# Shifted attention scores for a pair of heads in one matmul, with queries and keys stored in the order the buffers hold them

### Which function is being tuned?

```python
q = interfere(layernorm(x) @ Wq.T + bq)       # [32, 16, 128, 16, 4]
k = interfere(ctx @ Wk.T + bk)
v = interfere(ctx @ Wv.T + bv)
scores  = einsum('bhqdm,bhkdm->bhqkm', q, k) / sqrt(16)
weights = softmax(scores, axis=3)              # over keys
att = einsum('bhqkm,bhkdm->bhqdm', weights, v) @ Wo.T + bo
x = x + tanh(g_xattn) * att
h = layernorm(x)
s = softmax(h @ router_weight.T + router_bias) # top 8 of 64 kept as w
x = x + tanh(g_ffn) * (h * sum(w) + w @ expert_bias)
```

### What was edited?

The shifted scores now hold the keys of a pair of heads as the stationary side (96 rows, and two rows of ones below) and stream block-diagonal queries, 256 columns for two heads, with the high and low part of the maxima in two rows below. So each side exists in two forms: `qs`/`kbd` for the scores and `ks`/`qbd` for the shifted scores, each with two buffers in place of four, and both are loaded. Queries and keys are stored in DRAM with the three parts in the row order of the buffers (one part twice), so that a load is rows of 4 KB in three transfers; the projections store them with 24 transfers per half group in place of 2. Both rows of maxima are placed from SyncE's queue.

```diff
 # projection_stage, stores
-                    for st, out in ((st_hi[h], out_hi), (st_lo[h], out_lo)):
-                        sp.dma_start(out[bass.ds(g * tiles, tiles), :, h * BANK:(h + 1) * BANK].rearrange("b p n -> p b n"),
-                                     st[:, :, :, :].rearrange("p b c t -> p b (c t)")).then_inc(stored[h], 16)
+                    for e in range(HE):
+                        rows = slice(e * DK, (e + 1) * DK)
+                        for j, part in enumerate(slots):
+                            st = (st_hi, st_lo)[part][h]
+                            sp.dma_start(out_q[h, bass.ds(g * tiles, tiles), :, e % 2, j, :,
+                                               (e // 2) * QC * P:(e // 2 + 1) * QC * P].rearrange("b n d x -> d (b n) x"),
+                                         st[rows, :, :, :].rearrange("d b (n c) t -> d (b n) (c t)", c=QC)).then_inc(stored[h], 16)
...
 # attention_output_stage, buffers
-        qp = [sb(f"qp{n}", [QR, PAIRS, QC, P], F32R) for n in range(NQ)]
-        kbd = [sb(f"kbd{n}", [QR, 2, PAIRS, QC, P], F32R) for n in range(NQ)]
+        qs = [sb(f"qs{n}", [SR, PAIRS, QC, P], F32R) for n in range(2)]
+        kbd = [sb(f"kbd{n}", [SR, 2, PAIRS, QC, P], F32R) for n in range(2)]
+        ks = [sb(f"ks{n}", [QR, PAIRS, QC, P], F32R) for n in range(2)]
+        qbd = [sb(f"qbd{n}", [QR, 2, PAIRS, QC, P], F32R) for n in range(2)]
...
 # loads
-            def load_quarter(b, n):
...
-                wait(sp, shifted, (b - 1) * UB + (n + 1) * UQ)
...
+            def load_sides(stationary, masked, held, moved, done):
+
+                sp.dma_start(stationary[0:SR, :, :, :].bitcast(F32).rearrange("r q c t -> r (q c t)"),
+                             held.rearrange("a j d x -> (a j d) x")).then_inc(done, 16)
+                for a in range(2):
+                    r = a * SR // 2
+                    sp.dma_start(masked[r:r + SR // 2, a, :, :, :].bitcast(F32).rearrange("r q c t -> r (q c t)"),
+                                 moved[a].rearrange("j d x -> (j d) x")).then_inc(done, 16)
+
+            def load_for_scores(b, n):
...
+                wait(sp, scored, b * UB + (n - 1) * UQ)
+                load_sides(qs[n % 2], kbd[n % 2], q3[n // 2, b, n % 2], k3[n // 2, b, n % 2], s_in[n % 2])
+
+            def load_for_shifted(b, n):
...
+                wait(sp, shifted, b * UB + (n - 1) * UQ)
+                load_sides(ks[n % 2], qbd[n % 2], k3[n // 2, b, n % 2], q3[n // 2, b, n % 2], t_in[n % 2])
...
 # batch: order on SyncE, per quarter n
-                        load_quarter(b, n)
+                        load_for_scores(b, n)
...
+                    before = n < 1
+                    if not (isinstance(b, int) and not 0 <= b - before < B):
+                        load_for_shifted(b - before, (n - 1) % NQ)
...
 # shift
-                for h in range(UH):
-                    q, a = half * (UH // 2) + h // 2, h % 2
-                    last = nc.tensor.matmul(pT[u % 2][:, h, :], kbd[n][:, a, q, c, :], qp[n][:, q, c, :],
+                for j in range(UH // 2):
+                    q = half * (UH // 2) + j
+                    last = nc.tensor.matmul(pT[u % 2][:, 2 * j:2 * j + 2, :], ks[n % 2][:, q, c, :], qbd[n % 2][:, :, q, c, :],
                                             start=True, stop=True)
                 last.then_inc(shifted, 1)
```

More of the change, by code:

```diff
@@ L32 @@
 COUPLING = 0.1
+QC = 2
+NQ = KC // QC
+Q_SLOTS, K_SLOTS = (0, 1, 0), (0, 0, 1)
 PASSES = ((0, 0), (0, 1), (1, 0))
@@ L123, in _, with projection_stage @@
             dve.wait_ge(gates_ready, 1)
-def projection_stage(nc, k, tag, src, group, normalise, scale, w_t, b_t, out_hi, out_lo, w_n=None, b_n=None, out_n=None):
+def projection_stage(nc, k, tag, src, group, normalise, scale, w_t, b_t, out_q, slots, w_n=None, b_n=None, out_n=None):
     tiles = group // P
@@ L138, in projection_stage @@
     OB = 4
+    STORES = HE * len(slots)
     XR = tiles
@@ L237, in _ @@
             for h in range(halves):
-                sp.wait_ge(stored[h], 32 * groups)
+                sp.wait_ge(stored[h], 16 * STORES * groups)
             if natural:
@@ L278, in result_hi @@
                 if c % CH == 0:
-                    wait(act, stored[h], g * 32)
+                    wait(act, stored[h], g * 16 * STORES)
                 act.wait_ge(result, g * outs + c + 1)
@@ L584, in _, with attention_output_stage @@
             last.then_inc(r_turned, 1)
-def attention_output_stage(nc, k, q_hi, q_lo, k_hi, k_lo, v, x, out):
+def attention_output_stage(nc, k, q3, k3, v, x, out):
     UB = 2 * KC
     UH = HE // 2
-    QC = 2
-    NQ = KC // QC
     UQ = UB // NQ
     SR = 3 * PR
-    QR = SR + 4
+    QR = SR + 2
     VW = 32
     VC = DK + 1
-    HALF = PAIRS * QC
-    MOVES = 4
-    LOADS = 9
+    MOVES = 2
+    LOADS = 3
     RING = 8
@@ L697, in attention_output_stage @@
         zeroed, ones_set, strips_cleared = sem("zeroed"), sem("ones_set"), sem("strips_cleared")
-        qk_in = [sem(f"qk_in{n}") for n in range(NQ)]
-        m_in = [sem(f"m_in{n}") for n in range(NQ)]
+        s_in = [sem(f"s_in{n}") for n in range(2)]
+        t_in = [sem(f"t_in{n}") for n in range(2)]
+        m_in = [sem(f"m_in{n}") for n in range(2)]
         v_in = sem("v_in")
@@ L757, in _ @@
         def _(sp):
-            def load_quarter(b, n):
-                if isinstance(b, int) and b == 0:
-                    sp.wait_ge(zeroed, n + 1)
-                wait(sp, shifted, (b - 1) * UB + (n + 1) * UQ)
[L762 to L770, removed]
@@ L772, in place_maxima @@
-            def place_maxima(b, n):
[L774 to L778, removed]
+            def load_sides(stationary, masked, held, moved, done):
[5 more added lines that the diff above has]
+                                 moved[a].rearrange("j d x -> (j d) x")).then_inc(done, 16)
@@ new lines, in load_for_scores @@
+            def load_for_scores(b, n):
+                if isinstance(b, int) and b == 0 and n < 2:
+                    sp.wait_ge(zeroed, n + 1)
+                wait(sp, scored, b * UB + (n - 1) * UQ)
+                load_sides(qs[n % 2], kbd[n % 2], q3[n // 2, b, n % 2], k3[n // 2, b, n % 2], s_in[n % 2])
+            def load_for_shifted(b, n):
+                if isinstance(b, int) and b == 0 and n < 2:
+                    sp.wait_ge(zeroed, n + 3)
+                wait(sp, shifted, b * UB + (n - 1) * UQ)
+                load_sides(ks[n % 2], qbd[n % 2], k3[n // 2, b, n % 2], q3[n // 2, b, n % 2], t_in[n % 2])
@@ L780, in load_x @@
+            def place_maxima(b, n):
+                for part, ready in enumerate((m_hi, m_lo)):
+                    sp.wait_ge(ready, b * NQ + n + 1)
+                    r = SR + part
+                    sp.dma_start(qbd[n % 2][r:r + 1, :, :, :, :].bitcast(F32).rearrange("r a q c t -> r (a q c t)"),
+                                 mT[n % 2][part][:, :].bitcast(F32)).then_inc(m_in[n % 2], 16)
             def load_x(b, s):
@@ L819, in score @@
                 if u % UQ == 0:
-                    pe.wait_ge(qk_in[n], (b + 1) * (16 * LOADS))
+                    pe.wait_ge(s_in[n % 2], (b * 2 + n // 2 + 1) * (16 * LOADS))
                 wait(pe, maxed, U - 1)
@@ L823, in score @@
                     q = half * (UH // 2) + j
-                    last = nc.tensor.matmul(pS[u % 2][:, 2 * j:2 * j + 2, :], qp[n][0:SR, q, c, :], kbd[n][0:SR, :, q, c, :],
+                    last = nc.tensor.matmul(pS[u % 2][:, 2 * j:2 * j + 2, :], qs[n % 2][:, q, c, :], kbd[n % 2][:, :, q, c, :],
                                             start=True, stop=True)
@@ L834, in turn_m @@
                 if isinstance(b, int) and b == 0 and n < 2:
-                    pe.wait_ge(zeroed, NQ + n + 1)
+                    pe.wait_ge(zeroed, 4 + n + 1)
                 nc.tensor.transpose(pR[:, 0, :], nmax[n % 2][:, :], k.ident[:, :]).then_inc(m_turned, 1)
@@ L841, in shift @@
                 if u % UQ == 0:
-                    pe.wait_ge(m_in[n], (b + 1) * (16 * MOVES))
-                    if isinstance(b, int) and b == 0:
-                        pe.wait_ge(ones_set, 2 * (n + 1))
+                    pe.wait_ge(t_in[n % 2], (b * 2 + n // 2 + 1) * (16 * LOADS))
+                    pe.wait_ge(m_in[n % 2], (b * 2 + n // 2 + 1) * (16 * MOVES))
+                    if isinstance(b, int) and b == 0 and n < 2:
+                        pe.wait_ge(ones_set, n + 1)
                 wait(pe, exped, U - 1)
-                for h in range(UH):
-                    q, a = half * (UH // 2) + h // 2, h % 2
-                    last = nc.tensor.matmul(pT[u % 2][:, h, :], kbd[n][:, a, q, c, :], qp[n][:, q, c, :],
+                for j in range(UH // 2):
+                    q = half * (UH // 2) + j
+                    last = nc.tensor.matmul(pT[u % 2][:, 2 * j:2 * j + 2, :], ks[n % 2][:, q, c, :], qbd[n % 2][:, :, q, c, :],
                                             start=True, stop=True)
@@ L984, in split_m @@
                 act.wait_ge(m_turned, b * NQ + n + 1)
```

(26 more changed lines are left out.)

### What did one profiled run look like?

The page is one execution under the profiler, slowest core; times in us unless marked ns, Lnnn a source line. Parts: engine busy times, 40 slices in busy tenths (PEclk is TensorE's granted clock), DMA queues, the critical chain, the costliest instruction groups (busy, mean ns, idle before and its releaser), DMA issues. The chain is left out here.

```text
span 2453.8 us, 49389 instructions
## 1 busy us (share of the span) xinstructions
PE 2311.5 (94%) x17708; PEld 1990.0 (81%) x17708; DVE 1140.0 (46%) x2462; ACT 729.6 (30%) x1476; POOL 170.3 (7%) x272
## 2 busy tenths in 40 slices
PE   5999999999999699999957999999999999999997
PEld 4899899899899578888846888888888888888885
DVE  4212112112111343443335566766666666666674
ACT  3111011011011121121122444444444444444442
POOL 0000000000000000000001111011101111111101
PEclk9999999999999889999976999999999999999998
DMA  4222222222222414333245445444444444444441
GB/s 136 87 104 86 77 106 91 77 94 94 85 94 76 139 60 171 123 118 140 100 159 130 133 136 145 142 128 144 134 145 128 145 132 147 127 145 133 145 115 53
DMA packets 196803, 289.93 MB, mean 118 GB/s; under 512 B 32560, under 2 KB 134960, under 8 KB 196720
## 3 DMA queue, kind: packets, MB, share of 16 engines
q1 hardware_dynamic: 192096, 286.39, 37.0%
q10 hardware_dynamic: 4624, 2.40, 0.4%
HBM read 185.92 MB, written 100.66 MB: 117 GB/s over the span
## 5 line engine op out<-in xcount | busy, mean ns | idle before, releaser
L1118 DVE TENSOR_REDUCE at_nmax<-at_pS 128x4 f32<-128x512 f32 x512 | 351.0, 686 | 215.6 <-PE at_pS L824 214.6
L980 ACT ACTIVATE at_probT<-at_pT 128x512 f32<-128x512 f32 x512 | 305.6, 597 | 332.1 <-PE at_pT L848 320.9
L848 PE MATMUL at_pT<-at_qp,at_kbd 100*128 100x128 f32 x2048 | 303.7, 271 | 1.7 <-DMA at_qp<-at_mT_lo 1.5
L848 PEld LDWEIGHTS at_pT<-at_qp,at_kbd 100*128 100x128 f32 x2048 | 277.6, 195 | 3.2 <-DMA at_qp<-at_mT_lo 2.4
L824 PE MATMUL at_pS<-at_kbd,at_qp 96*128 96x256 f32 x1024 | 242.1, 319 | 16.6 <-DMA at_kbd<-k_lo 14.3
L281 ACT ACTIVATE kv_st_hi<-kv_pO,kv_bias_t 128x256 fp32r<-128x256 f32 x128 | 60.9, 476 | 630.4 <-PE kv_pO L445 630.4
L824 PEld LDWEIGHTS at_pS<-at_kbd,at_qp 96*128 96x128 f32 x1024 | 171.5, 199 | 36.8 <-DMA at_kbd<-k_lo 15.4
L355 DVE SCALAR_TENSOR_TENSOR kv_st_lo<-kv_pO,kv_bias_t,kv_st_hi 128x256 fp32r<-128x256 f32 x128 | 62.1, 485 | 297.2 <-ACT kv_st_hi L281 297.2
L373 DVE TENSOR_TENSOR kv_st_n<-kv_pO,kv_bias_n 128x512 f32<-128x512 f32 x64 | 44.3, 692 | 299.5 <-PE kv_pO L455 299.5
L896 PE MATMUL at_pY<-wo_hi,at_att_hi 128*128 128x512 f32 x512 | 148.1, 411 | 5.3 <-DVE at_att_lo L1141 3.5
L445 PE MATMUL kv_pO<-kv_actT_hi,kv_w_hi 128*128 128x256 f32 x1024 | 146.0, 285 | 1.5 <-DVE kv_actT_lo L348 1.5
(11 more groups left out here) (135 smaller groups left out, 3687.5 us busy)
## 6 DMA issues: line engine op xcount, KB each, us to landing
at_qp<-q_hi SPq DMA_DIRECT2D x256, 128.0 KB, 2.8
at_kbd<-k_hi SPq DMA_DIRECT2D x512, 64.0 KB, 2.8
kv_x<-in_ctx_dram SPq DMA_DIRECT2D x32, 512.0 KB, 4.2
k_hi<-kv_st_hi SPq DMA_DIRECT2D x32, 512.0 KB, 2.8
k_lo<-kv_st_lo SPq DMA_DIRECT2D x32, 512.0 KB, 3.7
v_rows<-kv_st_n SPq DMA_DIRECT2D x32, 512.0 KB, 2.7
q_x<-in_x_dram SPq DMA_DIRECT2D x32, 512.0 KB, 8.1
q_hi<-q_st_hi SPq DMA_DIRECT2D x16, 1024.0 KB, 4.3
```

What stands on the lines that cost most here:

```text
L848: last = nc.tensor.matmul(pT[u % 2][:, h, :], kbd[n][:, a, q, c, :], qp[n][:, q, c, :], start=True, stop=True)
L980: nc.scalar.activation(probT[u % RING][:, :, :], pT[u % 2][:, :, :], ACT.Exp).then_inc(exped, 1)
L1118: nc.vector.tensor_reduce(by_head[:, half * 2:half * 2 + 2, :, c], pS[u % 2][:, :, :].rearrange("p (j a) k -> p j a k", a=2), AX.X, ALU.ma ...
```

### How fast was the old version?

| what | us |
|---|---|
| median of three runs | 2456.56 |
| profiled execution, its own time | 2455.57 |
| its span in the trace | 2453.8 |
| TensorE matmuls busy | 2311.5 (94%) |
| weight loads busy | 1990.0 (81%) |
| VectorE busy | 1140.0 (46%) |
| ScalarE busy | 729.6 (30%) |
| shifted scores, matmuls at_pT (line 848), 2048 of them | 303.7 |
| scores, matmuls at_pS (line 824), 1024 of them | 242.1 |
| maxima, VectorE (line 1118), 512 of them | 351.0 |
| exponentials, ScalarE (line 980), 512 of them | 305.6 |

### What was predicted before the run?

The prediction took TensorE to bound the attention stage and summed 2457 - 66 (shorter matmuls) + 20 (load waits) + 16 (stores) = 2427, stated as 2428 us, with a range of 2388 to 2490 us.

### Did it help?

The edit cost 8.1% of the run time.

The changed kernel takes 2654.74 us (median of four runs, 2652.51 to 2668.51) beside 2456.39 us for the kernel before (four runs): a ratio of 1.081, 95% interval 1.0766 to 1.0854. It is slower by 198 us, where 28 us faster was forecast and 2490 us was the top of the range.

The account below looks back on a forecast made before the run.

Parts of the forecast that it names:

- TensorE is the limit in the attention, and four matmuls become two: 66 us saved: Attention: TensorE busy 390 of 400 us; pairing the shifted-score matmuls saves 0.13 us in each of 512 units, about 66 us.
- Doubled loads with two buffers: 20 us of waits: Attention: queries and keys loaded twice, 1.57 MB per quarter for 0.79, with two buffers left of four; 20 us of waits.
- The step that failed: Attention: where v's load joins, 2.1 MB take near 6 us at 360 GB/s plus 2.5 us to land, about a quarter.
- That 4 KB rows should move better than 1 KB pieces: Attention loads: the new 4 KB rows should move better than the 1 KB pieces; no separate size given.
- 24 stores where two stood per half group: 11 us more of issue, 16 us in all: Projections: stores at 0.45 us each delay x loads some 10 us; 2 us for each of eight query groups, 16 us.
- The key projection has slack: Key projection: its load has more slack, so the added stores were counted as costing nothing there.
- The strongest way to the other side: Attention: doubled loads miss their quarter, 128 waits of 0.9 us, 115 us, about 2490 us; chance of slower overall 0.26.

### Why was the prediction wrong?

**The main cause.** Of the 197 us between the two spans, 155 were lost before the attention began, and the largest part of them because each store of the queries now reads only 16 partitions of SBUF. Those transfers move 122 to 131 GB/s, where the stores of a half group (a group is 512 rows of x and leaves in two halves) moved 381 before, so that the loads of the next rows of x, issued behind them in the same queue, leave 25 us later than before. TensorE then stands still some 16 us in each of six groups (100 us), runs the same matmuls 26 us longer at a lower granted clock, and waits 26 us longer behind the last group for the output weights, whose loads come after the last stores. With the stores made to read all 128 partitions, and number of transfers, bytes and piece size kept, the rate was 268 GB/s and the attention began at 1360.5 us in place of 1453.6: 93 us of the 155. That run laid the pieces side by side in DRAM too, where they stand 4 KB apart in the changed kernel; what this did by itself was not tested, but before the change pieces 4 KB apart left 128 partitions at 381 GB/s. The keys' stores, which also read 16 partitions but are half as large, took the queue 0.5 us each in place of 1.0, so it is a rate and not a price per transfer. The Trainium skill's page "SBUF — State Buffer", section "Door 1: The DMA port swizzle (why `[64,N]` ≈ `[32,N]`)", says that a transfer's rate depends on how many of 16 ports its partitions reach, and that 16 neighbouring partitions reach four of them, for which it gives 104 to 109 GB/s. The trace bears out that 16 partitions are slow, and shows somewhat more than these figures, 122 to 131 GB/s; why it is more was not tested.

**TensorE is the limit in the attention, and four matmuls become two: 66 us saved.** Right in kind and nearly in size. The step from start to start fell from 0.39 to 0.24 us. With the new loads cut down to an eighth of their bytes the attention took 1103.5 us in place of 1155.6, so the change is worth some 52 us there once the data is there in time.

**Doubled loads with two buffers: 20 us of waits.** Queries and keys are loaded twice per quarter of a batch. The waits were named rightly, but the term was mis-sized: the loads cost 94 us (1197.1 less 1103.5), more than pairing saved, and the attention took 41.5 us longer than before. The step that failed took 360 GB/s, read from transfers over 128 partitions, as the rate for these loads. In the attention's bursts most microseconds moved 160 to 290 GB/s with every DMA engine counted as busy. Two of 28 microseconds of the changed kernel (length, busy time of TensorE, weight loads, VectorE, ScalarE and GpSimd, then the granted clock, the DMA engines' busy share and GB/s):

```profile
1822.00:1823.00 1.00, 1.00 (x8) 0.83 (x7) 0.85 (x5) 0.43 (x1) 0.00 (x0) 1.00 1.06 184
1823.00:1824.00 1.00, 1.00 (x8) 0.92 (x8) 0.75 (x3) 0.32 (x1) 0.00 (x0) 1.00 1.02 274
```

Some half of it comes with the loads onto 48 partitions: with the same bytes in two loads of 96 partitions each, the stage took 1147.1 us, 50 us less. The other 44 us went only when the bytes went. That is a difference of two runs and no measured part: the cut bytes include loads onto 48 partitions too. That 4 KB rows should move better than 1 KB pieces was not tested as such: over 96 partitions, pieces of 2 KB did no worse than pieces of 4 KB (1147.1 against 1157.4 us).

**24 stores where two stood per half group: 11 us more of issue, 16 us in all.** This is the step that missed by most. The chain was right: late loads of x, late normalisation, late transposes. Its length was not, at 155 us, and its end behind the last group, where the output weights wait for the last stores, was left out (26 us). The prediction priced a store by the 0.45 us that its issue takes, and asked neither how fast 128 KB leave from 16 partitions (about 1.0 us) nor whether 48 such stores, 48 us of them, fit a group of 47 us (375.8 us for eight groups before; the prediction took 43). They don't, so the slack of the group was gone before any load of x was issued. Even the issue term was too small: 24 transfers in place of three, all over 128 partitions, cost some 30 us (the attention began at 1360.5 against 1330.8), 22 us by the medians of the whole kernel. The last 33 us stay with the 1.5-fold bytes and the 1 KB pieces together, which no run told apart.

**The key projection has slack.** Right. Its stores too run from 16 partitions, at 114 to 149 GB/s for the most part, and the query projection's first result still started only 3.6 us later (874.2 against 870.6).

**The strongest way to the other side.** It was the doubled loads alone, at 0.9 us for each of 128 quarters, 115 us, for 2490 us. That sum does not come out: 2457 - 66 + 115 + 16 is 2522, so the top of the range lay below the prediction's own rival. The loads did cost 94 us, but the stores, with which the time went far past it, weren't seen as a rival.

In sum, in spans: 2453.8 + 93.1 (stores of 16 partitions) + 29.7 (number of stores) + 32.6 (their bytes and pieces) + 50.0 (loads onto 48 partitions) + 43.6 (doubled bytes) - 52.1 (pairing) = 2650.7. It closes by construction, as each term is the step from one reading to the next, so the agreement with the measured span proves nothing. The changes were made to the stores or to the loads, never to both, and how the terms add up when undone together was not run.

### What carries over to other kernels?

Price a DMA by the partitions it touches, not by bytes alone (here 122 to 131 GB/s from 16 partitions, 268 to 381 from 128): a layout that makes loads contiguous but cuts the stores into slices of 16 partitions can lose more at the store than it gains at the load. When a change multiplies the transfers in a queue, sum their time per loop iteration (moving and issue) and compare it with the iteration, then look for what stands behind them in the queue. And a shorter instruction stream pays only while the data still arrives in time: here 52 us of matmul time were bought with 94 us of loads. Last, follow late work past the loop too: here 26 us were lost behind the last group.

### What did the runs show of the hardware?

- The busy share of the DMA engines doesn't tell their rate. In the query projection they moved 131 GB/s at 0.86 with stores from 16 partitions, and with stores from 128 partitions 268 GB/s at 0.81 (24 transfers) and 342 GB/s at 1.04 (three).
- A stall of TensorE costs more than its own length. In the query projection 100 us of waits in 12 stalls went with 26 us more of busy time for the same 1760 matmuls (402.0 against 376.2 us, mean granted clock 0.88 against 0.99). In the changed kernel the engine stopped near 945.7 us, the granted clock fell from 1.00 to 0.50 (1.2 GHz of 2.4) near 951, and the matmuls from 957.8 to about 961 ran at that level. Behind the length stand the busy times of TensorE, weight loads, VectorE, ScalarE and GpSimd, then the granted clock, the DMA engines' busy share and GB/s:

```profile
950.00:951.00 1.00, 0.00 (x0) 0.00 (x0) 0.00 (x0) 0.00 (x0) 0.00 (x0) 0.87 0.93 119
951.00:952.00 1.00, 0.00 (x0) 0.00 (x0) 0.00 (x0) 0.00 (x0) 0.00 (x0) 0.50 0.93 308
...
959.00:960.00 1.00, 1.00 (x6) 0.90 (x5) 0.93 (x3) 0.80 (x2) 0.00 (x0) 0.50 0.00 0
...
961.00:962.00 1.00, 1.00 (x6) 0.83 (x5) 1.00 (x2) 0.00 (x0) 0.00 (x0) 1.00 0.03 8
```

- With a half group's stores in three transfers from all 128 partitions an idle time of only 2.2 us (until 954.1 us) was followed by such a drop too: the granted clock was 0.50 from 955 to 958 us, and the window from 952 to 960 us has a mean of 0.79.
